# Sparse experts on gathered rows, row-layout normalisations, and the diagonal with the first recurrence level in one product

### Which function is being tuned?

```python
# experts: D 128, F 512, E 8; every token weighs its two best experts
logits = x @ gate_w.T
routing_weights, selected = phi_routing(logits)        # top 2
wte = jnp.zeros((T, E)).at[jnp.arange(T)[:, None], selected].add(routing_weights)
for e in range(E):
    h = jax.nn.silu(x @ w1[e].T) * (x @ w3[e].T)
    out = out + wte[:, e:e + 1] * (h @ w2[e].T)
# recurrence: 4 heads of 128 keys and 32 values, 512 tokens
def step(h, xs):
    qi, ki, vi, wi = xs
    kv = ki[..., :, None] * vi[..., None, :]
    oi = jnp.einsum('bhk,bhkv->bhv', qi, h + u[None, :, :, None] * kv)
    h = h * jnp.exp(wi)[..., None] + kv
    return (h, oi)
# fp4: x, w and the hidden h (352 wide) go through this before their product
scale = jnp.maximum(jnp.max(jnp.abs(xb), axis=-1, keepdims=True) / 6.0, 1e-12)
xn = xb / scale
idx = jnp.searchsorted(_MID, jnp.abs(xn))
q = _GRID[idx] * jnp.sign(xn) * scale
```

### What was edited?

Each token goes to its two experts only. Routing counts the tokens of each expert with a triangular product, gives every expert whole blocks of 128 slots (at most 23 blocks), stores the normalised rows to memory, gathers each block's rows by an indirect transfer, multiplies in full float32 with the weights of an expert that is read from a register, scatters the results and adds them with their weights. The matmul of the scores uses centered gate weights and the layer norm's scale is applied behind it. The weights of the fp4 layer are quantised and turned in this phase. In the recurrence the diagonal and level 1 become one product, for which q and k are multiplied by patterns, and GpSimd multiplies the totals. In the fp4 phase the normalisation is done in rows, two masking steps become one absolute value on ScalarE, and GpSimd does one of the last steps.

```diff
+G = TOK // P
+BLOCKS = 2 * G + E - 1
+NB = BLOCKS + BLOCKS % 2
...
-    each(lambda j: nc.vector.reciprocal(j["amax"], j["scale"]), 2)
-    each(lambda j: TT(j["v"], j["src"], broadcast(j["amax"], 2, QB), ALU.mult), 3)
-    each(lambda j: TS(bits(j["m"]), bits(j["v"]), EXPONENT, None, ALU.bitwise_and), 4)
-    each(lambda j: TS(j["m"], j["m"], 1.0, MAGIC, ALU.max, ALU.mult), 5)
-    each(lambda j: STT(j["v"], j["v"], NUDGE, j["m"], ALU.mult, ALU.add), 6)
-    each(lambda j: TT(j["v"], j["v"], j["m"], ALU.subtract), 7)
+    each(lambda j: TS(j["amax"], j["scale"], -NUDGE, None, ALU.mult), 2)
+    each(lambda j: nc.vector.reciprocal(j["amax"], j["amax"]), 3)
+    each(lambda j: TT(j["v"], j["src"], broadcast(j["amax"], 2, QB), ALU.mult), 4)
+    each(lambda j: STT(j["v"], j["m"], SMALL * MAGIC, j["v"], ALU.max, ALU.add), 6)
+    each(lambda j: STT(j["v"], j["m"], SMALL * MAGIC, j["v"], ALU.max, ALU.subtract), 7)
...
+    nc.scalar.activation(j["m"], j["v"], ACT.Abs, scale=MAGIC).then_inc(step[j["chain"]], 1)
...
+            def gather(b):
+                pool.indirect_dma_start(out=picked[:, b, :], out_offset=None, in_=rows_dram,
+                                        in_offset=bass.IndirectOffsetOnAxis(ap=token[:, b:b + 1], axis=0)
+                                        ).then_inc(gathered[b % AHEAD], 16)
+            pool.wait_ge(rows_stored, 16 * SEQS)
+            pool.wait_ge(step, TOKENS)
+            for b in range(AHEAD):
+                gather(b)
+            for b in range(BLOCKS):
+                pool.wait_ge(y_ready, b + 1)
+                pool.indirect_dma_start(out=back_dram, out_offset=bass.IndirectOffsetOnAxis(ap=dest[:, b:b + 1], axis=0),
+                                        in_=y_rows[:, b, :], in_offset=None).then_inc(scattered, 16)
+                if b + AHEAD < BLOCKS:
+                    pool.wait_ge(picked_turned, b + 1)
+                    gather(b + AHEAD)
...
+            TS(held[:], counts[:, GE:GE + E], float(P - 1), None, ALU.add).then_inc(step, 1)
+            dve.wait_ge(step, 1)
+            TS(held[:], held[:], 7, None, ALU.logical_shift_right).then_inc(step, 1)
...
+            def stage_weights(b):
+                offset = dve.value_load(expert_at[0:1, b:b + 1], min_val=0, max_val=(E - 1) * 3 * F)
+                nc.vector.tensor_copy(staged[:, b % 2, :], wf[:, bass.ds(offset, 2 * F)]).then_inc(weights_staged, 1)
...
+            for b in range(BLOCKS):
+                dve.wait_ge(silu_ready, b + 1)
+                dve.wait_ge(upped, b + 1)
+                if b >= 2:
+                    dve.wait_ge(y_mm, b - 1)
+                TT(h[:, b % 2, :], b3[b % 2][:], silu[:, b % 2, :], ALU.mult).then_inc(h_ready, 1)
+                if b + 2 < BLOCKS:
+                    stage_weights(b + 2)
...
+                if b in QUANTISE:
+                    quantise_weights(dve, QUANTISE[b])
...
-            def up(bank, w, q):
-                i, e, c, _ = place(q)
-                for k, (wk, xk) in enumerate(PARTS):
-                    last = nc.tensor.matmul(bank[:], w[:, wk, e, c * P:(c + 1) * P], xp[:, i, xk, :],
-                                            start=(k == 0), stop=(k == 2))
-                return last
...
+            mm(counts, chosen_w[:, 0, :], flat, start=True, stop=False)
+            for s in range(1, G + 1):
+                last = mm(counts[:, s * E:], chosen_w[:, 1, :], flat[:, 0:(G + 1 - s) * E], start=False, stop=(s == G))
+            last.then_inc(tables, 1)
+            keep_warm(nc, b3[0][:], x[:, 0:N], 3)
...
+            for q in range(BLOCKS + 1):
+                if q < BLOCKS:
+                    offsets[q] = pe.value_load(expert_at[0:1, q:q + 1], min_val=0, max_val=(E - 1) * 3 * F)
+                    pe.wait_ge(picked_ready, q + 1)
+                    pe.wait_ge(weights_staged, q + 1)
                     if q >= 2:
                         pe.wait_ge(silu_ready, q - 1)
...
+                    elif q == 0:
+                        pe.wait_ge(rows_copied, G)
+                    for c in range(FC):
+                        last = mm(b1[q % 2][:, c * P:(c + 1) * P], staged[:, q % 2, SILU_W + c * P:SILU_W + (c + 1) * P],
+                                  picked_t[:, q % 2, :], start=True, stop=True)
+                    last.then_inc(gated, 1)
+                    if q + 1 < BLOCKS:
+                        turn_picked(q + 1)
                     if q >= 2:
                         pe.wait_ge(h_ready, q - 1)
...
+                    for c in range(FC):
+                        last = mm(b3[q % 2][:, c * P:(c + 1) * P], staged[:, q % 2, UP_W + c * P:UP_W + (c + 1) * P],
+                                  picked_t[:, q % 2, :], start=True, stop=True)
+                    last.then_inc(upped, 1)
+                if q >= 1:
+                    b = q - 1
+                    pe.wait_ge(h_ready, b + 1)
+                    if b >= 1:
+                        pe.wait_ge(y_ready, b)
+                    for c in range(FC):
+                        last = mm(y_bank[:, 0:P], h[:, b % 2, c * P:(c + 1) * P],
+                                  wf[:, bass.ds(offsets[b] + (DOWN_W + c * P), P)], start=(c == 0), stop=(c == FC - 1))
+                    last.then_inc(y_mm, 1)
...
+            pe.wait_ge(scattered, 16 * BLOCKS)
+            keep_warm(nc, b1[0][:], x[:, 0:N], 4)
...
+            copy_picked(0)
+            for q in range(BLOCKS + 2):
                 if q >= 2:
...
+                    b = q - 2
+                    act.wait_ge(y_mm, b + 1)
+                    A(y_rows[:, b, :], y_bank[:, 0:P], ACT.Copy).then_inc(y_ready, 1)
+                if q < BLOCKS:
                     act.wait_ge(gated, q + 1)
                     if q >= 2:
                         act.wait_ge(h_ready, q - 1)
...
+                    A(silu[:, q % 2, :], b1[q % 2][:], ACT.Silu).then_inc(silu_ready, 1)
+                if q + 1 < BLOCKS:
+                    copy_picked(q + 1)
...
+                    nc.gpsimd.tensor_tensor(uk[:, u, :, j, :], k[:, u, :, j, :], broadcast(own[:, 1, j, :], 1, T),
+                                            ALU.mult).then_inc(uk_ready[u], 1)
+            for l, h in enumerate(LEVELS):
+                for u in range(U):
+                    pool.wait_ge(q_scaled[u], l + 1)
+                    pool.wait_ge(k_scaled[u], l + 1)
+                    total = halves(decay, u, h)[:, :, :, 0]
+                    nc.gpsimd.tensor_tensor(total[:, :, 0], total[:, :, 0], total[:, :, 1], ALU.mult).then_inc(total_ready[u], 1)
...
-                            last = mm(B[(t + 1) % 4][:, j * C:(j + 1) * C], k[:, u, t, j, :], uq[:, u, t, j, :],
-                                      start=True, stop=True)
-                        last.then_inc(diag_mm[u], 1)
-                elif s <= NL:
+                            last = mm(B[t][:, j * C:(j + 1) * C], uk[:, u, t, j, :], uq[:, u, t, j, :], start=True, stop=True)
+                        last.then_inc(near_mm[u], 1)
...
-                    for t in range(T):
-                        dve.wait_ge(diag_mm[u], t + 1)
-                        TT(S[:, u, t, :, :], B[(t + 1) % 4].rearrange("p (h c) -> p h c", c=C),
-                           broadcast(eye, 1, H), ALU.mult).then_inc(diag_ready[u], 1)
+                    dve.wait_ge(near_ready, 1)
+                    for n, t in enumerate([*range(1, T), 0]):
+                        dve.wait_ge(near_mm[u], n + 1)
+                        last = TT(S[:, u, t, :, :], B[t].rearrange("p (h c) -> p h c", c=C), broadcast(near[:], 1, H), ALU.mult)
+                    last.then_inc(merged[u], 1)
...
-                    if l < MASKED:
+                    if 1 <= l < MASKED:
...
-                    dve.wait_ge(q_scaled[u], l + 1)
-                    TT(total[:, :, 0], total[:, :, 0], total[:, :, 1], ALU.mult).then_inc(total_ready[u], 1)
-                elif s == NL + 1:
-                    if u == 0:
-                        quantise_weights(dve, BEFORE)
-                elif s == NL + 3:
-                    if u == 0:
-                        quantise_weights(dve, AFTER)
...
-                mm(centered[u][:], center, seq(u), start=True, stop=True).then_inc(centered_ready, 1)
-            pe.wait_ge(w_quantised, 1)
-            wr = flat(w_ffn[:])
...
+                for b in (2, 3):
+                    for t in range(SUB):
+                        last = mm(bank[u][b][:, t * P:(t + 1) * P], seq(u)[:, t * P:(t + 1) * P], center, start=True, stop=True)
+                    last.then_inc(x_rowed[u], 1)
...
+                nc.gpsimd.tensor_tensor(j["dst"], j["v"], broadcast(j["scale"], 2, QB), ALU.mult).then_inc(h_quantised[0], 1)
...
+                for t in range(SUB):
+                    A(flat(x_rows[:, u, :, :])[:, t * P:(t + 1) * P], bank[u][2][:, t * P:(t + 1) * P], ACT.Square, scale=P ** -0.5,
+                      accum_out=var[:, u, t:t + 1]).then_inc(x_squared[u], 1)
+                act.wait_ge(x_squared[u], SUB)
```

(217 more changed lines are left out.)

656 lines of the change are left out of this document (305 added, 351 removed).

### What did one profiled run look like?

The page is one execution under the profiler, slowest core; times in us unless marked ns, Lnnn a source line. Parts: engine busy times, 40 slices in busy tenths (PEclk is TensorE's granted clock), DMA queues, the critical chain, the costliest instruction groups (busy, mean ns, idle before and its releaser), DMA issues. The chain is left out here.

```text
span 385.5 us, 4830 instructions; the slowest of 8 cores (382.2 to 385.5 us)
## 1 busy us (share of the span) xinstructions
PE 350.5 (91%) x1779; PEld 241.8 (63%) x1779; DVE 283.9 (74%) x461; ACT 195.1 (51%) x340; POOL 4.9 (1%) x12
## 2 busy tenths in 40 slices
PE   6699898999999999999979999998689899888486
PEld 2243376777777777777742465498679788255264
DVE  0498968788887777776664791088999898558994
ACT  2656847777555566665546887470000551453121
POOL 2000200000000000000000000000000000000000
PEclk9889999999999999999999999699999999999869
DMA  7965220000000000000000000000000000000001
GB/s 198 313 153 157 89 84 0 0 2 0 1 2 1 0 2 0 0 3 1 0 2 0 0 0 0 2 0 2 1 2 0 4 2 2 0 0 2 1 0 54
DMA packets 3575, 10.37 MB, mean 27 GB/s; under 512 B 576, under 2 KB 1440, under 8 KB 3552
## 3 DMA queue, kind: packets, MB, share of 16 engines
q1 hardware_dynamic: 3552, 10.07, 8.9%
HBM read 9.54 MB, written 0.52 MB: 26 GB/s over the span
## 5 line engine op out<-in xcount | busy, mean ns | idle before, releaser
L745 PE MATMUL moe_b<-moe_xp,moe_parts 128*128 128x512 f32 x384 | 100.0, 395 | 0.2 <-DVE moe_xp L673 0.2
L745 PEld LDWEIGHTS moe_b<-moe_xp,moe_parts 128*128 128x128 f32 x384 | 72.0, 188 | 17.8 <-issue 1.0
L691 DVE TENSOR_TENSOR moe_h<-moe_b,moe_silu 128x512 f32<-128x512 f32 x64 | 44.2, 690 | 35.4 <-PE moe_b L745 34.2
L842 ACT ACTIVATE moe_silu<-moe_b 128x512 f32<-128x512 f32 x64 | 38.3, 599 | 56.3 <-PE moe_b L745 56.3
L780 PE MATMUL moe_y<-moe_hp,moe_parts 128*128 128x512 f32 x192 | 57.4, 407 | 2.0 <-DVE moe_hp L696 1.7
L696 DVE TENSOR_TENSOR moe_hp<-moe_h,moe_hp 128x512 fp32r<-128x512 f32 x64 | 43.6, 682 | 0.0
L780 PEld LDWEIGHTS moe_y<-moe_hp,moe_parts 128*128 128x128 f32 x192 | 34.4, 188 | 14.5 <-DVE moe_hp L696 4.3
L834 ACT ACTIVATE moe_hp<-moe_h 128x512 fp32r<-128x512 f32 x64 | 39.9, 624 | 0.4 <-DVE moe_h L691 0.4
L1093 PE MATMUL l1a_quad<-l1a_q,l1a_k 128*128 128x128 f32 x320 | 37.2, 276 | 0.0
L1093 PEld LDWEIGHTS l1a_quad<-l1a_q,l1a_k 128*128 128x128 f32 x320 | 36.4, 192 | 0.2
L1242 ACT ACTIVATE l1a_S<-l1a_quad 16x256 f32<-16x256 f32 (+2 forms) x14 | 7.4, 529 | 48.2 <-PE l1a_quad L1093 43.6
(11 more groups left out here) (244 smaller groups left out, 505.5 us busy)
## 6 DMA issues: line engine op xcount, KB each, us to landing
moe_raw<-in_moe_weights SPq DMA_DIRECT2D x8, 768.0 KB, 7.9
l_wide<-in_l_wide SPq DMA_DIRECT2D x1, 856.5 KB, 15.2
x<-in_x SPq DMA_DIRECT2D x2, 256.0 KB, 4.9
out_x<-x SPq DMA_DIRECT2D x2, 256.0 KB, 2.0
masks<-in_c_masks SPq DMA_DIRECT2D x1, 448.0 KB, 13.9
l_weights<-in_l_weights SPq DMA_DIRECT2D x1, 325.5 KB, 7.0
matrices<-in_c_matrices SPq DMA_DIRECT2D x1, 320.0 KB, 3.3
w_ffn<-in_L_ffn_w_down SPq DMA_DIRECT2D x1, 176.0 KB, 10.7
```

The costliest lines, as they stand in the source:

```text
L691: nc.vector.tensor_tensor(h[:, q % 2, :], b3[q % 2][:], silu[:, q % 2, :], ALU.mult).then_inc(h_ready, 1)
L745: last = nc.tensor.matmul(bank[:], w[:, wk, e, c * P:(c + 1) * P], xp[:, i, xk, :], start=(k == 0), stop=(k == 2))
L842: nc.scalar.activation(silu[:, q % 2, :], b1[q % 2][:], ACT.Silu).then_inc(silu_ready, 1)
```

### How long did it take before?

| what | value |
|---|---|
| time, median of 3 runs | 407.86 us (406.24 to 408.02) |
| profiled execution, its own time | 387.23 us |
| its span on the slowest core | 385.5 us |
| TensorE busy | 350.5 us (91%), 1779 matmul records |
| VectorE busy | 283.9 us (74%) |
| ScalarE busy | 195.1 us (51%) |
| GpSimd busy | 4.9 us (1%) |
| read from memory | 9.54 MB |

### What was expected?

TensorE was taken to bound the expert stage and VectorE the recurrence; 407.9 us less 44 (experts), 10 (recurrence) and 11 (fp4) gave 343 us, with 2 us allowed for GpSimd lagging: 345 us, range 326 to 370 us.

### Faster or slower?

Faster: a run takes 17.6% less time than it did.

The changed kernel takes 327.25 us (median of six runs, 319.7 to 332.2) against 397.42 us for the kernel before in the same comparison (median of six, 388.2 to 408.0). The ratio of the faster runs of both is 0.824, with a 95% interval of 0.821 to 0.827; even in these, two or more cores had a lower TensorE clock than the others and set the time of the changed kernel, and the times of the later runs are given without such cores.

The account below looks back on a forecast made before the run.

Parts of the forecast that it names:

- The stage and its surroundings: From first attention's end to the recurrence: 116 us forecast against 160 us before, 44 us less.
- The block: Expert stage: 128 gathered rows take 3.0 us of TensorE plus 0.7 us of unshown costs, 3.7 us; 23 take 85 us.
- The routing chain with its cold clock: Ahead of the blocks: some 35 small dependent VectorE operations, products and two transfers, 18 us, plus 3 us for falling clock.
- the end behind the blocks: After the expert blocks: last scatter, reload and weighted sum, 10 us.
- the recurrence: VectorE is the limit; masked copies of the first level go and totals move to GpSimd, 10 us less.
- the totals: Recurrence: these VectorE passes, first level 2.5 us, about 7 us in all, move to GpSimd.
- the first level's masked copies: Recurrence: two VectorE copies of 1.84 us go, part of the 10 us saving.
- the fp4 part: Fewer VectorE passes (0.52 us on four hidden halves, some 0.89 us), row-layout normalisation, weights quantised earlier: 11 us less.
- The slower side: Expert blocks: helper work leaves TensorE at half clock, 7 us a block, kernel about 420 us; chance of slower 0.06.

### Why was the prediction right, and which terms were off?

The main cause of the gain is the sparse expert stage: every token goes to two experts instead of eight, and TensorE, which sets the pace of this stage, has less to multiply. It was forecast that TensorE bounds this stage, that two experts a token in 23 blocks of full-precision products cut its work, and that this is most of the gain. With this stage alone, and the recurrence's core and fp4 part of before, the kernel took 328.3 us (mean of two runs) against 389.4 us: 61 us of a whole gain of about 78 us (389.4 to 311 us, the latter on another chip). TensorE was busy 67.1 of 68 us in the blocks, 149 of 152 us in the dense stage before, and four blocks more, all empty, made the kernel's cores 11 to 17 us slower. The stage and its surroundings were forecast to save 44 us; on core 4, one of the cores that kept their clock, the recurrence started 67 us earlier.

The block was mis-sized. It was put at 3.7 us: 3.0 us of TensorE and 0.7 us for address loads, staging and transfers. On core 4 a block started every 2.79 us in the steady part, so those 0.7 us lay wholly beside TensorE; from first to last the 23 took 64.2 us there, with the first blocks at half clock. Only on the cores of one die did a block cost more, 3.5 us on core 1 (76.5 us for 22 steps), and that came from the indirect transfers: with plain transfers in their place all cores needed 61.5 to 63.9 us and the slowest core spanned 300 us.

The serial parts around the blocks were sized well, though by estimates with no row behind them. The routing chain with its cold clock was put at 21 us and took 20 us (34.4 to 54.3 us on core 4); the end behind the blocks was put at 10 us and took 12 us. Left out was that the first attention also ends 5 us earlier (34.4 against 39.4 us on core 4), probably as the splitting of expert weights is gone from its engines (6.8 us of ScalarE and 4.5 us of VectorE before).

For the recurrence 10 us were forecast, on the ground that VectorE is its limit: about 7 us from the totals (the products that carry the decay to the next level), which move to GpSimd, and the rest from the first level's masked copies. The stage became 9 us shorter (131.5 to 122.5 us), but for other reasons, so the fit of this number is luck. Putting the totals back on VectorE cost 0.6 to 1.5 us of this stage. They take 7.9 us there and 16 us on GpSimd. 2.1 us come back as the k scaling (the multiplication of the keys by the decay) grows from 1.22 to 1.37 us in the mean, nearly all of it in the one pass beside GpSimd's first total (2.92 us). And VectorE isn't the limit all through: on core 4 it also stands 4.3 us for TensorE's products between the levels, against 3.4 us with the totals on VectorE. What else hides the saving wasn't taken apart.

Putting back the separate diagonal and first level as well cost 6.8 us, so the merged product with its one masked copy less is worth some 5 us. The other 2 us were there already with the recurrence's core of before (129.5 us with the new expert stage alone), so they lie in the smaller changes around it; they weren't taken apart.

The Trainium skill (GPSIMD Engine Reference, Specifications) says that GpSimd shares its SBUF interfaces with VectorE and contends with instructions that have two SBUF inputs, and by its section on Engine selection a two-input pass is about twice as slow there. By both the trace agrees: the k scaling that runs beside GpSimd's first total has two inputs in SBUF and takes 2.92 instead of 1.22 us, and the last fp4 pass takes 1.68 us on GpSimd and 0.89 us on VectorE.

For the fp4 part 11 us were forecast and 7 to 8 us came (50.8 to 43.0 us on core 4, 50.0 to 43.0 us on most others). Moving the quantisation of the weights out of the recurrence, counted in those 11, was worth nearly nothing: with its core of before the recurrence took 129.5 us with this quantisation inside and 129.3 us without, so those passes had cost the stage no time. What else of the 11 us failed to come stays open.

The slower side, a block of 7 us at half clock, didn't come about: on core 4 the granted clock was 0.69 from 54.3 to 64 us and 1.00 from there to 118 us, 0.95 over the whole of the blocks. On core 1, with its stalls, it was still 0.94.

The absolute forecast, 345 us, started from 407.9 us, while the same kernel took 388 to 391 us in ten other runs. The forecast ratio is 0.846, the measured one 0.824; with no core at low clock it is nearer 0.80. The savings were forecast as 63 us in sum and are about 78 us, mostly more from the blocks and the first attention. That the measured 327 us lies near the forecast is partly luck: the start was some 18 us too high and the changed kernel was measured with cores at low clock, without which it takes 311 us.

### What carries over to other kernels?

Where one engine is busy all through a stage, count its work after the change first, and charge helpers (address loads, staging copies, transfers issued blocks ahead) only by what their own engines' rows leave no room for. Passes moved from VectorE to GpSimd can be worth much less than their duration on VectorE (here 1 to 2 of 7.9 us); look for the pass beside them that gets slower, and for the engine that becomes the next limit. Compare the cores with each other before pricing a block: a stall that one die alone shows is a term of its own.

### What was not expected of the hardware?

With indirect transfers issued by GpSimd the cores of one die, 0 to 3, needed 70.5 to 76.5 us for the blocks and those of the other 63 to 64 us; when the kernel was run again on another chip it was cores 4 to 7 that were slower, at 67 to 73 us. ScalarE stood up to 3.7 us at a time with its input ready. Plain transfers of the same bytes took it away. How such a transfer holds up ScalarE stays open.

Neighbouring cores can have a lower clock than the rest in the same execution. In the profiled one core 6 nearly kept pace with core 4 to the start of the recurrence, and then needed 136 us for it and core 4 123 us. Two windows of core 6, with the granted clock third from the end:

```profile
188.00:243.00 55.00, 50.90 (x501) 49.44 (x501) 45.89 (x39) 8.67 (x16) 15.01 (x13) 0.79 0.00 1
243.00:270.00 27.00, 27.00 (x209) 20.98 (x207) 8.78 (x19) 8.27 (x15) 0.24 (x1) 0.69 0.01 1
```

Core 4 was granted 0.97 and 1.00 in the same windows, with TensorE busy 48.92 and 23.65 us. What lowers the clock of a pair of cores stays open. The kernel before showed the same on neighbouring cores in some runs, so it is no effect of the change.
